# One-hot matrices six chunks ahead in a ring of eight, row indices a whole turn ahead in a doubled buffer

**Profile.** One profiled execution on the slowest core, in us unless ns is written; L12 is line 12 of the kernel. 1 busy time (PEld: TensorE's weight loads), 2 busy tenths in 40 slices (PEclk: granted clock), 3 DMA queues, 4 the chain that ended last, 5 costly groups with the idle time before them and its releaser, 6 DMA issues.

```text
span 17783.8 us, 289327 instructions
## 1 busy us (share of the span) xinstructions
PE 12877.7 (72%) x54826; PEld 7133.5 (40%) x54826; DVE 10567.0 (59%) x32727; ACT 3337.9 (19%) x5926; POOL 11395.4 (64%) x11204
## 2 busy tenths in 40 slices
PE   5665333348887887777777778777656556999998
PEld 3332222223334333444454445333322223777776
DVE  6665333345555556655555555555555555788888
ACT  0000000010001000333323332333233332122222
POOL 5776666656665666455555555555567775777776
PEclk9999999999987997888888887988766665999999
DMA  7711111126654665555555555555411111555665
GB/s 307 286 26 17 9 9 9 9 66 178 178 167 130 179 178 136 167 183 183 184 164 185 181 184 146 157 156 155 119 37 33 33 33 41 147 153 153 153 153 123
DMA packets 1508275, 2269.36 MB, mean 128 GB/s; under 512 B 728651, under 2 KB 932811, under 8 KB 1488940
## 3 DMA queue, kind: packets, MB, share of 16 engines
q1 hardware_dynamic: 1065744, 1740.76, 30.6%
q0 software_dynamic: 417280, 476.00, 14.3%
q10 hardware_dynamic: 24348, 42.84, 0.7%
HBM read 1926.62 MB, written 331.85 MB: 127 GB/s over the span
## 4 chain that ended last, share of the span: by engine, by line
PE 60%; DVE 18%; issue 12%; DVEq 5%; DMA 3%; ACT 2%; POOL 0%; SPq 0%; POOLq 0%; ACTq 0%
PE psum L1644 19%; PE psum L1628 16%; DVE wide L1227 8%; PE psum L1799 4%; DVE ring L1141 3%; DVEq L1154 3%; PE psum L1700 3%; PE psum L1707 3%; PE psum L1825 3%; PE psum L1703 2%; PE psum L1814 2%; DVE agg L1151 2%; DMA a_d<-wide 1%; PE psum L1588 1%; PE psum L1863 1%
## 5 line engine op out<-in xcount | busy, mean ns | idle before, releaser
L648 POOL DMA_INDIRECT ring<-table,idx x10592 | 10485.7, 990 | 5330.7 <-issue 3093.2
L1628 PE MATMUL psum<-ring 128*64 128x128 f32 (+1 forms) x17856 | 4324.8, 355 | 4431.5 <-DVE ring L1141 2631.5
L1151 DVE TENSOR_TENSOR agg<-psum,agg 64x128 f32 (+1 forms) x10592 | 3004.8, 284 | 4503.1 <-PE psum L1628 4072.1
L1628 PEld LDWEIGHTS psum<-ring 128*64 128x64 f32 (+1 forms) x17856 | 2601.5, 186 | 6932.1 <-issue 4952.1
L1644 PE MATMUL psum<-xn_flat,stage 128*64 128x512 f32 (+3 forms) x8820 | 4412.8, 630 | 6.9 <-DMA xn_flat<-a_d 6.9
L1141 DVE TENSOR_SCALAR ring<-iota,dst_l,weight 128x128 f32<-128x128 f32 x7264 | 2513.2, 352 | 722.0 <-issue 720.0
L719 ACT COPY idx<-src_i 128x4 int32 (+1 forms) x2232 | 430.6, 193 | 10027.1 <-PE psum L1628 9985.2
L1644 PEld LDWEIGHTS psum<-xn_flat,stage 128*64 128x64 f32 (+1 forms) x8820 | 1418.0, 183 | 1495.2 <-issue 1453.1
L1227 DVE RECIPROCAL wide<-wide 128x512 f32<-128x512 f32 x416 | 1391.3, 3344 | 45.4 <-ACT wide L795 41.2
L673 POOL DMA_INDIRECT a_d<-wide x544 | 857.7, 1577 | 541.7 <-DMA a_d<-wide 510.1
L1306 DVE TENSOR_SCALAR wide<-psum,wide 128x128 f32<-128x128 f32 x544 | 190.9, 351 | 1258.1 <-PE psum L1724 1258.1
(11 more groups left out here) (249 smaller groups left out, 11923.0 us busy)
## 6 DMA issues: line engine op xcount, KB each, us to landing
xn_flat<-a_d SPq DMA_DIRECT2D x1960, 512.0 KB
a_d<-wide SPq DMA_DIRECT2D x9, 25088.0 KB
ring<-table,idx POOLq DMA_INDIRECT x10592
wide<-in_dst_rows SPq DMA_DIRECT2D x208, 512.0 KB
stage<-table SPq DMA_DIRECT2D x490, 128.0 KB
wide<-w_table SPq DMA_DIRECT2D x1664, 32.0 KB
wide<-edge_d SPq DMA_DIRECT2D x208, 256.0 KB
wide<-mask_d SPq DMA_DIRECT2D x416, 128.0 KB
```

The costliest lines, as they stand in the source:

```text
L648: pool.indirect_dma_start(gathered[:, k, 0:PASS_WIDTH[q]], None, table, bass.IndirectOffsetOnAxis(ap=idx[:, k:k + 1], axis=0))\
L1151: dve.tensor_tensor(to, (window3[k % 2] if q == 7 else window[k % 4])[0:w], to, ALU.add).then_inc(added, 1)
L1628: pe.matmul(window[k % 4][0:w], gathered[:, k, 0:w], onehot[:, k % 4, :], start=True, stop=True)\
```

**Starting point.**

- time, median of 3 runs: 17769.1 us
- the profiled execution's own time: 17785.84 us
- its span in the profile: 17783.8 us
- mean granted TensorE clock, share of full speed: 0.876
- TensorE matmul busy: 12877.7 us (72%)
- VectorE busy: 10567.0 us (59%)
- GpSimd busy: 11395.4 us (64%)
- gathers of L648: 10592, 10485.7 us busy

**Task.**

```python
h = jnp.maximum(_layernorm(x, axis=-1), 0.0)
x = x + _L0_gnn_ref(...)     # 3 layers: segment_sum(edge_weight[:, None] * (h @ W[i])[src], dst), PReLU, batch norm
h = jnp.maximum(_layernorm(x, axis=-1), 0.0)
x = x + _L1_gnn_ref(...)     # 3 layers: segment_sum(norm[:, None] * (h @ W.T + b)[src], dst), ReLU
h = jnp.maximum(_layernorm(x, axis=-1), 0.0)
x = x + _L2_gnn_ref(...)     # segment_sum((h * norm_l[:, None])[src], dst)
h = jnp.maximum(_layernorm(x, axis=-1), 0.0)
x = x + _L3_gnn_ref(...)     # d = gelu(ln(gelu(ln(attr @ Wd1 + bd1)) @ Wd2 + bd2)) for each edge, then attention
```

**Patch.** The ring of one-hot matrices grows from four to eight. VectorE builds the first six before a pass; then in each chunk it builds the matrix of chunk n + 6 and adds the window of chunk n. `idx` has two halves, and ScalarE copies all 16 indices of the next turn at once into the half not in use, when the turn before is summed. In GpSimd's loops two turns stand in a body, one for each half. The matmuls that count nodes move one chunk later in TensorE's order, behind the next chunk's sum. The number of PSUM windows (four) and the gather slots (16) stay.

```diff
@@ -51,6 +51,8 @@
 FILLS = 2 * PAIRS + 1
 ENTRY = P * 2 * COLS
 HIST_RING = 4
+LEAD = 6
+ONEHOTS = 8
 COUNTED = 12
 PAIR_LAYERS = 26
 LAYER_AT = [n * PAIR_TURNS * K // PAIR_LAYERS + 1 for n in range(PAIR_LAYERS)]
@@ -181,9 +183,9 @@
         dst_l = sb("dst_l", [P, CHUNKS])
         weight = sb("weight", [P, CHUNKS])
         base = sb("base", [1, CHUNKS], I32)
-        ring = sb("ring", [P, 2560])
+        ring = sb("ring", [P, K * P + ONEHOTS * P])
         stage = sb("stage", [P, 2, SB * 192])
-        idx = sb("idx", [P, K], I32)
+        idx = sb("idx", [P, 2, K], I32)
         ident = sb("ident", [P, P])
         zero_rows = sb("zero_rows", [P, 64])
         guard = sb("guard", [P, 1])
@@ -222,7 +224,7 @@
         end_a = sb("end_a", [P, 1], I32)
 
         gathered = ring[:, 0:K * P].rearrange("p (k w) -> p k w", k=K)
-        onehot = ring[:, K * P:2560].rearrange("p (k w) -> p k w", k=4)
+        onehot = ring[:, K * P:(K + ONEHOTS) * P].rearrange("p (k w) -> p k w", k=ONEHOTS)
         zbuf = ring[:, 0:2 * SC].rearrange("p (h c) -> p h c", h=2)
         ln_stats = ring[:, 2 * SC:2 * SC + 6 * BLOCKS].rearrange("p (b w) -> p b w", w=6)
         relu_neg = [ring[0:D, x * BN_PART:(x + 1) * BN_PART] for x in range(2)]
@@ -643,28 +645,27 @@
                     pool.wait_ge(z_ready, f * STEPS + i + 1)
                     pool.memset(agg[0:width, i * SC:(i + 1) * SC], 0.0).then_inc(zero_done, 1)
 
-            def gather(q, k):
+            def gather(q, x, k):
                 table = table128 if PASS_WIDTH[q] == 128 else table64
                 pool.indirect_dma_start(gathered[:, k, 0:PASS_WIDTH[q]], None, table,
-                                        bass.IndirectOffsetOnAxis(ap=idx[:, k:k + 1], axis=0))\
+                                        bass.IndirectOffsetOnAxis(ap=idx[:, x, k:k + 1], axis=0))\
                     .then_inc(gathered_s[k], 16)
 
             def gather_pass(q):
 
                 for h in range(2):
                     pool.wait_ge(stored[h], 16 * (stored_at(STAGE_OF[q]) + STEPS // 2))
-                def turn(t, u=None, x=None):
+                def turn(t, x, u=None):
                     g = TURN0(q) + t
+                    pool.wait_ge(idx_ready, g + 1)
                     if u is not None:
                         pool.wait_ge(put_ready, 2 * u + 2)
                     for k in range(K):
-                        if k % 4 == 0:
-                            pool.wait_ge(idx_ready, 4 * g + k // 4 + 1)
-                        if not (q == 0 and isinstance(t, int)):
+                        if not (q == 0 and isinstance(t, int) and t == 0):
 
                             pool.wait_ge(summed, g * K + k - K + 1)
                             settle(pool)
-                        gather(q, k)
+                        gather(q, x, k)
                         if u is not None:
 
                             if not (isinstance(u, int) and u == 0 and k == 0):
@@ -713,18 +716,19 @@
             own = Own(act, act_own)
             eps = small[:, 0:1]
 
-            def copy_idx(turn, h):
-
-                of = first_i[:, 4 * h:4 * h + 4] if turn is None else src_i[:, bass.ds(turn * K + 4 * h, 4)]
-                act.copy(idx[:, 4 * h:4 * h + 4], of).then_inc(idx_ready, 1)
-
-            def next_idx(q, t, h):
-
-                act.wait_ge(summed, PASS0(q) + t * K + 4 * h + 4)
+            def copy_idx(turn, x):
+
+                of = first_i[:] if turn is None else src_i[:, bass.ds(turn * K, K)]
+                act.copy(idx[:, x, :], of).then_inc(idx_ready, 1)
+
+            def next_idx(q, t, x):
+
+                if not (q == 0 and isinstance(t, int) and t == 0):
+                    act.wait_ge(summed, PASS0(q) + t * K)
                 if isinstance(t, int) and t == PASS_TURNS[q] - 1:
-                    copy_idx(None if q == 6 else 0, h)
+                    copy_idx(None if q == 6 else 0, 1 - x)
                 else:
-                    copy_idx(t + 1, h)
+                    copy_idx(t + 1, 1 - x)
 
             def prologue(f, m, i, h):
                 name, source, wi, wo, finish = STAGES[f]
@@ -812,10 +815,9 @@
                     for j in turns(act, TURNS // 2, peel=0, tail=1):
                         for par in range(2):
                             t = 2 * j + par
-                            for h in range(4):
-                                if h != 2:
-                                    edge_step(par, EDGE_TURN0(q) + t, min(h, 2))
-                                next_idx(q, t, h)
+                            next_idx(q, t, par)
+                            for n in range(3):
+                                edge_step(par, EDGE_TURN0(q) + t, n)
                     return
                 if q == EDGE_PASSES[0]:
                     act.dma_start(e_in, edge_rows(q, 0, 0)).then_inc(e_loaded, 16)
@@ -837,16 +839,15 @@
 
                                     act.wait_ge(e_act, 3 * g + 3)
                                     act.dma_start(edge_cols(q, i, layer // 2), e_out).then_inc(e_stored, 16)
-                        if n % 4 == 3:
-                            next_idx(q, i * PAIR_TURNS + n // K, n % K // 4)
+                        if n % K == 0:
+                            next_idx(q, i * PAIR_TURNS + n // K, n // K % 2)
                 for t in range(PAIRS * PAIR_TURNS, POOL_TURNS):
-                    for h in range(4):
-                        next_idx(q, t, h)
+                    next_idx(q, t, t % 2)
 
             def idx_pass(q):
-                for t in turns(act, PASS_TURNS[q], peel=0, tail=1):
-                    for h in range(4):
-                        next_idx(q, t, h)
+                for j in turns(act, PASS_TURNS[q] // 2, peel=q == 0, tail=1):
+                    for x in range(2):
+                        next_idx(q, 2 * j + x, x)
 
             def agg_ready(q):
                 act.wait_ge(added, PASS0(q + 1))
@@ -1135,11 +1136,15 @@
 
             def build_onehot(q, n, col, k):
 
-                if not (isinstance(n, int) and n < 4):
-                    dve.wait_ge(summed, n - 3)
+                if not (isinstance(n, int) and n < ONEHOTS):
+                    dve.wait_ge(summed, n - ONEHOTS + 1)
                 scale = 1.0 if q == 6 else weight[:, bass.ds(col, 1)]
-                dve.tensor_scalar(onehot[:, k % 4, :], iota[:], dst_l[:, bass.ds(col, 1)], scale, ALU.is_equal,
+                dve.tensor_scalar(onehot[:, k % ONEHOTS, :], iota[:], dst_l[:, bass.ds(col, 1)], scale, ALU.is_equal,
                                   ALU.mult).then_inc(onehot_ready, 1)
+
+            def first_onehots(q):
+                for k in range(LEAD):
+                    build_onehot(q, PASS0(q) + k, k, k)
 
             def add_window(q, n, k, begin):
                 dve.wait_ge(summed, n + 1)
@@ -1171,6 +1176,7 @@
 
             def dense_pass(q, each, turn):
 
+                first_onehots(q)
                 for i in own.turns(PAIRS, each, peel=0):
                     dve.wait_ge(dense_added, TILE0(q) + 2 * i)
                     settle(dve)
@@ -1184,15 +1190,14 @@
 
             def aggregate(q, t, beside=None):
                 begin = window_begins(t * K, K)
+                last = isinstance(t, int) and t == PASS_TURNS[q] - 1
                 for k in range(K):
                     n = PASS0(q) + t * K + k
-                    build_onehot(q, n, t * K + k, k)
-                    if k >= 2:
-                        add_window(q, n - 2, k - 2, begin[k - 2])
+                    if not (last and k + LEAD >= K):
+                        build_onehot(q, n + LEAD, t * K + k + LEAD, k + LEAD)
                     if beside and k in beside:
                         beside[k]()
-                for k in (K - 2, K - 1):
-                    add_window(q, PASS0(q) + t * K + k, k, begin[k])
+                    add_window(q, n, k, begin[k])
 
             def bn_stage(q):
 
@@ -1625,7 +1632,7 @@
                 pe.wait_ge(gathered_s[k], 16 * (TURN0(q) + t + 1))
                 if not (isinstance(n, int) and n < 4):
                     pe.wait_ge(added, n - 3)
-                pe.matmul(window[k % 4][0:w], gathered[:, k, 0:w], onehot[:, k % 4, :], start=True, stop=True)\
+                pe.matmul(window[k % 4][0:w], gathered[:, k, 0:w], onehot[:, k % ONEHOTS, :], start=True, stop=True)\
                     .then_inc(summed, 1)
 
             def multiply_block(q, i, e, both):
@@ -1737,13 +1744,15 @@
             def first_turn(t, u=None, x=None):
                 for k in range(K):
                     sum_chunk(0, t, k)
-                    count_step(t * K, k)
+                    if k:
+                        count_step(t * K, k - 1)
                     if u is not None:
                         turn_keys(u, x, k)
                         if k:
                             sum_same(u, k - 1)
                 if u is not None:
                     sum_same(u, K - 1)
+                count_step(t * K, K - 1)
 
             node_stage(0)
```

(35 more changed lines are left out.)

**Forecast.** Gathers were taken to pace passes 0 and 6, TensorE's stalls for one-hot matrices to slow passes 1 to 5. Savings of 1035 us (passes 3 to 5) and 180 us (1 and 2), about 1,215 us, gave 16555 us, range 16300 to 16980.

**Effect.** The kernel now needs 7.3% less time.

The changed kernel takes 16479.21 us (median of 4 runs, 16472.08 to 16488.38) against 17769.55 us before; the ratio is 0.9274, 95% interval 0.9258 to 0.9290. The forecast was 16555 us, with a range from 16300 to 16980 us. The profiled execution took 16483.96 us, its span is 16481.9 us, and the mean granted TensorE clock rose from 0.876 to 0.893.

A forecast was written before the change was run, and what follows sets the result against it.

The forecast's parts named there:

- Passes 0, 6 and 7 were counted as nothing: Passes 0 and 6, paced by GpSimd's gathers, and the attention, whose order does not change: no gain counted.
- TensorE stalls for matrices in passes 1 to 5: VectorE's reciprocals and turn-start register loads delay one-hot matrices; gain 345 us for each of passes 3 to 5, 180 us for passes 1 and 2.
- The sum stopped at 1.35 us per chunk in pass 3: Pass 3 falls from 1.656 to about 1.35 us per chunk, between TensorE's 1.283 us and some rest at block ends.
- Four free windows: With six matrices ahead, TensorE goes on until four PSUM windows fill, about four chunks or 5 us, covering either stop.
- The limit of the windows: Rival: VectorE empties four PSUM windows only behind its reciprocals, so time stays about 17770 us; within 0.2% given 0.03.
- Copying the indices a turn ahead: Index copies before GpSimd's gathers: adds nothing of its own, but lets GpSimd keep its pace.

**Why the prediction was right, and where some of its terms were off.**

The main cause of the measured 7.3% is that TensorE no longer stands still for a one-hot matrix while VectorE is busy with something else. VectorE runs in order; in passes 3 to 5 it is held by a reciprocal of 3.34 us and a multiply of 0.75 us once per layer of the edge network, and in all of passes 1 to 5 it loads 16 start columns when a turn begins, with no matrix in stock. TensorE's waits for a matrix, 319.6 us of 1500 in pass 3 and 124.2 us of 1000 in pass 1, are gone in the changed kernel. With the lead, the ring and the later count matmuls alone, and the index copies as before, the kernel took 0.9277 of the time before, against 0.9274 for the whole change. With the reciprocal cut to 32 of its 512 columns in the old kernel, and nothing else, passes 3 to 5 fell from about 1832 to 1443 to 1471 us, as the change makes them (1447 to 1472 us).

**Passes 0, 6 and 7 were counted as nothing, since GpSimd's gathers or an unchanged order set them.** Right for 6 and 7 (2.5 and 2.3 us more). Pass 0 gained 20.8 us. About 13 us of it lie at the one place where the scatters begin, a gap of GpSimd that shrank from 20.24 to 7.27 us. The gap is 7.43 us with the matrices and counts changed and the index copies left as before, so it is not the copies that shortened it; why it shrank is open.

**TensorE stalls for matrices in passes 1 to 5, because of the reciprocals and the starts of turns.** Right, and the sizes were close: 345 us forecast for each of passes 3 to 5 and 368.5 to 378.7 us measured, 90 us for each of passes 1 and 2 and 83.1 and 87.7 us measured. With a lead of two instead of six, passes 1 and 2 already have all of their gain and passes 3 to 5 only 521 of their 1117 us. So the reciprocals need more than two matrices. For the starts of turns two seem enough, but that is not shown: the count matmuls were moved in that kernel too. The old trace gives the sizes of the two stalls in pass 3, 7500 to 9000 us: of 329 us that TensorE stood idle before a chunk's product, about 252 us overlap a reciprocal, and about 64 us more lie before the first chunk of a turn.

**The sum stopped at 1.35 us per chunk in pass 3.** It came to 1.309 us; over passes 3 to 5 that is 82 us more gain than forecast, about the whole of the 76 us that the forecast was too long. The term held TensorE's busy time at its old 1.283 us and named the clock only as what might lower it. The clock rose from 0.88 to 0.96 as the gaps closed, and took 0.120 us per gather out of the busy time, a third of the gain in pass 3. It also left TensorE 0.067 us of idle time per chunk, and 0.146 us were measured. The two errors have opposite signs, so that the number came so close is partly luck: with the idle time as measured and the busy time of before, a chunk would take 1.43 us, and passes 3 to 5 would save about 760 us and not 1117 (an estimate from these rows).

**Four free windows, about four chunks or 5 us, were said to cover either stop.** This step was off, and it is why the idle time was forecast too small. TensorE still waited 118.6 us of 1200 us in pass 3 for the add that frees a window, in 94 waits. A chunk's own product takes a quarter of a microsecond, and the 1.3 us per chunk is an average with dense blocks in it; where four products follow each other without a block, they fill the windows in 1.05 us and TensorE stands 2.65 us. With the reciprocals short in the changed kernel, this wait fell to 1.9 us of 1000 us, and passes 3 to 5 gave another 42 to 56 us each (0.9274 to 0.9181 of the time before). A lead of four gives the time of a lead of six (0.9276 and 0.9274): past four, the windows are the limit. In passes 1 and 2 another product took over instead: TensorE waited 91.5 us of 1000 us in pass 1 for the operands of the count matmuls, which VectorE still builds only one chunk ahead (before, it waited 124.2 us for one-hot matrices). The forecast named no such wait. The limit of the windows was the mechanism that had been named as the way to no gain. It is real, but it took about 154 of some 1270 us that passes 3 to 5 could give, and not all. That more windows would win these back was not tried. The Trainium skill, "Perfetto Trace Analysis", section "Optimization Strategy", says that a gap which repeats on the busiest engine can mean too few SBUF or PSUM buffers. The wait for a window fits this, though more windows were not run. The first wait, for a matrix in SBUF, was one of order and not of buffers alone: with a ring of eight and a lead of two TensorE still waited 170.5 us of 1200 us in pass 3 for a matrix.

**Copying the indices a turn ahead was said to add nothing of its own, but to let GpSimd keep its pace.** Half right. Alone in the old kernel it gave 72 us (ratio 0.9956, 0.9939 to 0.9973). On top of the matrices it gave nothing that can be told apart (0.9277 to 0.9274), so GpSimd did not need it for its pace. In the old trace GpSimd had waited 294.3 us of 1500 us in pass 3 for ScalarE's copies. With those early this fell to 13.8 us, and its wait for TensorE rose from 129.8 to 420.5 us. The wait for the copies was mostly a symptom.

The gains do not add: in passes 3 to 5 the whole change took 1117 us off, short reciprocals alone 1138 us, and both together 1272 us. So with short reciprocals the change is worth another 134 us, and there GpSimd's pace of 1.25 us a gather is the floor (1.248 us measured). What stays open is how the saved time divides between the stalls, the clock and GpSimd's reserve of 16 gathered chunks, since none of them was changed alone, and what the later count matmuls do by themselves.

**What to carry to other kernels.**

A small product that an in-order engine makes just in time is likely to stall its user when that engine has a long instruction in its program. Build it as far ahead as the next buffer in the chain reaches, here the four PSUM windows: a lead of six gave no more than one of four. And look for the next product that is made with little lead, as the count operands were here in passes 1 and 2. A wait that the trace names is worth something only if removing it doesn't hand it to the engine behind, so look first at what the named engine was waiting for itself. The Trainium skill, "Perfetto Trace Analysis", section "Optimizing Scalar/DVE Operations", advises to break up an instruction of an engine that isn't saturated but makes bubbles elsewhere. Here VectorE was busy for 847.52 us of 1500 in pass 3 of the old kernel, and cutting its reciprocal to 32 of 512 columns, which leaves work out, gave 6.5%, nearly the whole effect of the deeper ring; splitting it into parts was not tried.

**What the runs showed of the hardware.**

- The reciprocal of 512 columns took 3344 ns and of 32 columns 345 ns, so 2999 / 480 = 6.2 ns for each column more; the multiply with two tensor inputs on 512 columns took 0.75 us. One reciprocal is as long as twelve adds of a window (0.28 us).
- The 16 register loads at the start of a turn are no busy time in any row. They show only as idle time of VectorE before the next matrix, put down to "issue". In pass 3 of the changed kernel, 7200 to 8400 us, this comes 56 times in 57 turns, 1.16 us on average; the row below is one of 4.14 us, where a block of 16 turns and its loop end as well. That it is the loads is read from their place in the program.

```profile
DVE ring L1142 <- issue: 65.1, 56, 4.4
...
7720.70 0.35 DVE L1142 TENSOR_SCALAR ring<-iota,dst_l,weight 128x128 f32<-128x128 f32 x1 [4.14 <-issue]
```

- GpSimd's gathers of 128 rows followed each other at 1.25 us at best (0.94 us and a gap of 0.30 us; the closest two starts in the kernels before and after are 1.242 us apart), for 64 and for 128 columns alike.
- The share of time that TensorE is busy does not by itself tell the granted clock. In pass 6 of the changed kernel TensorE was busy for 66% of the time at a clock of 0.57 (before, 60% at 0.61). In pass 0 it was busy for 67% at 1.00, and in its last part, 2000 to 3600 us, for 34% at 1.00. What makes the difference was not tried.
